# Degrees, hop biases, edge sizes and high parts moved between the engines of a two-graph GNN kernel

**Profiler page.** The page is one execution under the profiler, slowest core; times in us unless marked ns, Lnnn a source line. Parts: engine busy times, 40 slices in busy tenths (PEclk is TensorE's granted clock), DMA queues, the critical chain, the costliest instruction groups (busy, mean ns, idle before and its releaser), DMA issues.

```text
span 132.5 us, 2772 instructions; the slowest of 8 cores (127.7 to 132.5 us)
## 1 busy us (share of the span) xinstructions
PE 119.5 (90%) x789; PEld 109.0 (82%) x789; DVE 94.3 (71%) x263; ACT 58.9 (44%) x123; POOL 21.7 (16%) x31
## 2 busy tenths in 40 slices
PE   4967999999789989999999999999999999999900
PEld 4955989788489889999988987787899999999900
DVE  1405344815999998849999799688798954749962
ACT  2641121359999654001124695262818406550360
POOL 4000000000000000002122000000025968920440
PEclk9997556999999999959999999999999999999997
DMA  3899998400002975630000000000000000000045
GB/s 82 196 283 311 306 319 164 49 0 2 0 0 62 278 272 184 203 121 0 0 0 5 0 2 0 0 0 5 2 0 0 5 2 0 0 5 0 0 150 169
DMA packets 7282, 10.53 MB, mean 79 GB/s; under 512 B 475, under 2 KB 3940, under 8 KB 7268
## 3 DMA queue, kind: packets, MB, share of 16 engines
q1 hardware_dynamic: 6836, 9.84, 25.3%
q10 hardware_dynamic: 432, 0.52, 1.6%
HBM read 9.31 MB, written 1.05 MB: 78 GB/s over the span
## 4 chain that ended last, share of the span: by engine, by line
PE 66%; DVE 12%; issue 8%; DMA 4%; ACT 3%; SPq 2%; POOL 1%; DVEq 1%; POOLq 1%; ACTq 0%
PE banks L267 61%; DMA bk_in<-L_gnn_bk 4%; PE banks L279 3%; DVE attn L864 2%; DVE big_lo L794 1%; SPq L201 1%; DVE two_lo L794 1%; PE banks L323 1%; POOL rstd L1260 1%; ACT attn L623 1%; DVE stats L949 1%; DVE xw L922 1%; DVE inc_t L875 1%; ACT two_hi L563 1%; DVE mean_var L944 1%
## 5 line engine op out<-in xcount | busy, mean ns | idle before, releaser
L1260 POOL TENSOR_TENSOR rstd<-var,minus_half 128x2 f32<-128x2 f32 x12 | 8.5, 706 | 105.0 <-DVE var L953 105.0
L267 PE MATMUL banks<-two_hi,big_hi 128*128 128x258 f32 x32 | 9.4, 294 | 2.0 <-ACT si_row L563 1.2
L563 ACT ACTIVATE two_hi<-x 128x256 fp32r<-128x256 f32 x8 | 3.3, 419 | 17.1 <-DVE x L959 17.1
L267 PE MATMUL banks<-one_hi,big_hi 128*128 128x256 f32 x32 | 9.8, 307 | 0.0
L267 PE MATMUL banks<-one_lo,big_hi 128*128 128x256 f32 x32 | 9.6, 300 | 0.0
L267 PE MATMUL banks<-one_hi,big_lo 128*128 128x256 f32 x32 | 9.6, 300 | 0.0
L267 PE MATMUL banks<-w_hi,big_hi 128*128 128x256 f32 x32 | 9.5, 296 | 0.0
L267 PE MATMUL banks<-w_hi,big_lo 128*128 128x256 f32 x32 | 9.0, 283 | 0.0
L267 PE MATMUL banks<-w_lo,big_hi 128*128 128x256 f32 x32 | 9.0, 283 | 0.0
L563 ACT ACTIVATE one_hi<-xw 128x256 fp32r<-128x256 f32 x16 | 6.0, 411 | 6.8 <-DVE xw L1008 3.5
L267 PE MATMUL banks<-two_hi,big_lo 128*128 128x258 f32 x32 | 9.0, 281 | 0.0
(11 more groups left out here) (146 smaller groups left out, 390.3 us busy)
## 6 DMA issues: line engine op xcount, KB each, us to landing
adj_in<-adjt SPq DMA_DIRECT2D x4, 512.0 KB, 9.4
adj_in<-adj SPq DMA_DIRECT2D x2, 1024.0 KB, 6.4
x_in<-x SPq DMA_DIRECT2D x2, 512.0 KB, 11.8
out<-xw SPq DMA_DIRECT2D x4, 256.0 KB, 2.1
xw<-L_gnn_Wk SPq DMA_DIRECT2D x4, 128.0 KB, 4.1
attn<-xt SPq DMA_DIRECT2D x2, 256.0 KB, 6.7
attn<-L_gnn_W SPq DMA_DIRECT2D x1, 512.0 KB, 7.3
adj_in<-L_gnn_W SPq DMA_DIRECT2D x1, 512.0 KB, 3.7
```

The lines of the kernel that those rows point to most:

```text
L267: last = nc.tensor.matmul(to, left, right, start=(start and t == 0), stop=(stop and t == len(terms) - 1))
L563: nc.scalar.activation(dst, src, ACT.Copy, scale=scale).then_inc(signal, 1)
L1260: nc.gpsimd.tensor_tensor(rstd[n][g][:, b], var[n][g][:, b], minus_half[:, b], ALU.pow).then_inc(rstd_done[n][g], 1)
```

**Timings so far.**

| what | before |
|---|---|
| time, median of 2 runs | 133.8 us (133.67 to 133.93) |
| the profiled execution's own time | 134.08 us |
| its span on the slowest core (core 2) | 132.5 us |
| spans of the 8 cores | 127.7 to 132.5 us |
| mean granted TensorE clock of the cores | 0.931 to 0.981 |
| PE busy | 119.5 us (90%) |
| VectorE (DVE) busy | 94.3 us (71%) |
| ScalarE (ACT) busy | 58.9 us (44%) |
| GpSimd (POOL) busy | 21.7 us (16%) |

**Computes.**

```python
# layer 0: attention, two hops
e = leaky_relu(sj[None, :] + si[:, None] + ab, 0.2)
alpha = adj * exp(e)
transition = alpha / (alpha.sum(-1) + 1e-12)
H, Xk = 0, x
for k in range(3):
    H = H + Xk @ Wk[k] + bk[k]
    Xk = transition @ Xk
x = layernorm(x + relu(H))
# layer 1: hypergraph convolution, twice
def conv(x, W, b):
    H = (adj != 0)
    Dn = 1 / (H @ adj[0, :])          # node degrees
    Be = 1 / H.sum(axis=0)            # edge sizes
    return Dn * (H @ (Be * (H.T @ (x @ W.T)))) + b
h = layernorm512(relu(conv(x, W1, b1))) * gamma + beta
x = layernorm(x + (conv(h, W2, b2) + x))
```

**Change tried.**

- Degrees: no matmuls. VectorE multiplies `adj != 0` by the first row of `adj` (loaded across the partitions) and sums along the row, one pass for each of the 8 node blocks; the inverses are made for each graph.
- Edge sizes: ScalarE sums `inc_t` along its rows, one pass for each of the 8 edge blocks; the column of ones is no longer used in the edges of x.
- Hop biases: the three rows are loaded across the partitions, summed on GpSimd, and added on GpSimd to the projected `xw` of each graph.
- Epsilon: `bn_aggr` gets a third triple beside the two of `bn_stats`, with count 0, mean 0 and epsilon times the width; the separate additions go.
- High parts of `alpha`, of the second graph's x and of `Wk[2]` are made on GpSimd instead of ScalarE. All four blocks of `xw` of the first graph are copied out on ScalarE instead of VectorE.
- Hop one goes by output block, with inverses of the row sums for each pair of blocks; the loads and the step lists of all engines have new orders.

```diff
-            def degrees():
-                pe.wait_ge(v_done[1], V_FIRST + NB - 1)
-                for g in range(G):
-                    pe.wait_ge(inc_t_done[g], NB)
-                    pe.wait_ge(w_steps[g], 2)
-                    for r in range(NB):
-                        last = product(bank_deg[:, r, g, :], [(at(inc_t[g], e, r), w_col[g][:, e, :])
-                                                              for e in range(NB)])
-                last.then_inc(dn_steps, 1)
...
+            def degree(g, *blocks):
+                dve.wait_ge(w_row_loaded[g], DMA)
+                for c in blocks:
+                    nc.vector.scalar_tensor_tensor(adj_in[g][:, c, :], adj_in[g][:, c, :], 0.0, w_row[g][:, :],
+                                                   ALU.not_equal, ALU.mult, accum_out=deg[g][:, 0, c:c + 1]
+                                                   ).then_inc(dn_steps[g], 1)
...
+            def edge_sizes(g, *blocks):
+                for e in blocks:
+                    act.wait_ge(inc_t_done[g], e + 1)
+                    act.wait_ge(al_lo_done[g], NB)
+                    if e > 0:
+                        act.wait_ge(be_steps[g], e)
+                    nc.scalar.activation(attn[g][:, 2 - 2 * g, :], f32(inc_t[g][:, e, :]), ACT.Copy,
+                                         accum_out=be_count[g][:, e:e + 1]).then_inc(be_steps[g], 1)
...
-                    product(bank_xw[r], terms[:1], stop=False)
-                    hop_biases(r)
-                    product(bank_xw[r], terms[1:], start=False).then_inc(xw_ps[1], 1)
+                    product(bank_xw[r], terms).then_inc(xw_ps[1], 1)
...
+            def bias():
+                pool.wait_ge(bk_loaded, DMA)
+                for k in range(1, KS):
+                    nc.gpsimd.tensor_tensor(bias_row, bias_row, bk_rows[:, k, :], ALU.add).then_inc(bias_steps, 1)
+                    pool.wait_ge(bias_steps, k)
+
+            def add_bias(g):
+                pool.wait_ge(bias_steps, KS - 1)
+                pool.wait_ge(xw_done[g], NB)
+                ys = xw[g][:, :, D:2 * D]
+                nc.gpsimd.tensor_tensor(ys, ys, bias_row.rearrange("p (a c) -> p a c", a=1).to_broadcast([P, NB, D]),
+                                        ALU.add).then_inc(bias_done[g], 1)
...
+            def hi_of(dst, src, signal):
+                nc.gpsimd.tensor_scalar(dst, src, 1.0, 0.0, ALU.mult, ALU.add).then_inc(signal, 1)
...
+            def alpha_hi(g, j):
+                pool.wait_ge(alpha_done[g], j + 1)
+                hi_of(al_hi[g][:, j, :], attn[g][:, j, :], al_hi_done[g])
...
+            def epsilons():
+                nc.gpsimd.memset(stats_all[:, :, :, :, 6:8], 0.0).then_inc(eps_done, 1)
+                nc.gpsimd.memset(stats_all[:, 0:3:2, :, :, 8:9], EPS_LN * D).then_inc(eps_done, 1)
+                nc.gpsimd.memset(stats_all[:, 1:2, :, :, 8:9], EPS_LN * HID).then_inc(eps_done, 1)
...
-            def add_eps(n, g, pair):
-                dve.wait_ge(ln_steps[n][g], LN_MEANS[pair])
-                nc.vector.tensor_scalar(var[n][g][:, PAIR[pair]], mean_var[n][g][:, PAIR[pair], 1], EPS_LN, None,
-                                        ALU.add).then_inc(ln_steps[n][g], 1)
...
-            keep_warm(8)
             zero_banks()
-            project_first(0, 0, 1, 2, 3)
-            project_first(1, 0, 1, 2, 3)
+            project_first(0, 2)
+            project_first(0, 0)
+            keep_warm(8)
+            project_first(1, 2)
+            project_first(1, 0)
             vector_columns()
-            add_hop_biases()
-            project_first(2, 0, 1)
-            score_columns()
-            project_first(2, 2, 3)
-            project_y2(0, 0, 1, 2, 3)
-            project_xw(0, 1)
+            project_first(2, 0)
+            score_weights()
+            project_first(0, 1)
+            score_constant()
+            project_y2(0, 0)
+            project_y2(0, 1)
+            project_y2(0, 2)
+            project_y2(0, 3)
+            project_first(1, 1)
+            project_first(2, 1)
+            project_y2(1, 0)
             transpose_si(0)
```

More of the change, by code:

```diff
@@ L74, in gnn_resnorm @@
         rowsum, rowinv = sb2("rowsum", [P, NB]), sb2("rowinv", [P, NB])
[L75 to L79, removed]
+        w_row = si_row
+        deg = sb2("deg", [P, 3, NB])
+        dn = sb2("dn", [P, NB])
+        be_count, be_safe, be = (sb2(n, [P, NB]) for n in ("be_count", "be_safe", "be"))
+        stats_all = sb("stats", [P, 3, G, NB, 9])
+        stats = [[stats_all[:, n, g, :, :] for g in range(G)] for n in range(3)]
         mean_var = [sb2(f"mean_var{n}_", [P, NB, 2]) for n in range(3)]
-        var = [sb2(f"var{n}_", [P, NB]) for n in range(3)]
         rstd = [sb2(f"rstd{n}_", [P, NB]) for n in range(3)]
@@ L160, in gnn_resnorm @@
-        v_done, v_hi_done, v_lo_done, sum_done, res_done = (
-            sem2(n) for n in ("v_done", "v_hi_done", "v_lo_done", "sum_done", "res_done"))
-        ln_steps = [sem2(f"ln{n}_steps") for n in range(3)]
+                              "z_ps", "ht_ps", "hw_ps", "y_ps"))
+        xt_lo_done, y2_hi_done, y2_lo_done, score_cols = (
+            sem2(n) for n in ("xt_lo_done", "y2_hi_done", "y2_lo_done", "score_cols"))
+        xt_hi_done = sem2("xt_hi_done")
+        lrelu_steps, exp_done, alpha_done, al_lo_done, xw_done = (
+            sem2(n) for n in ("lrelu_steps", "exp_done", "alpha_done", "al_lo_done", "xw_done"))
@@ L163, in gnn_resnorm @@
+        al_hi_done = sem2("al_hi_done")
+        row_steps, v_done, v_hi_done, v_lo_done, sum_done, res_done = (
+            sem2(n) for n in ("row_steps", "v_done", "v_hi_done", "v_lo_done", "sum_done", "res_done"))
+        stats_done, mean_done = sem2("stats_done"), sem2("mean_done")
+        eps_done = sem("eps_done")
         ln_shift_done = sem2("ln_shift_done")
-        rstd_done = [sem2(f"rstd{n}_done") for n in range(3)]
+        rstd_done = sem2("rstd_done")
         x1_done, x1_hi_done, x1_lo_done, x1_b2_done = (
@@ L197, in load_next_xt, with load_wb @@
                     sp.dma_start(xt_raw[1][:, k, :], xt[1, k * P:(k + 1) * P, :]).then_inc(xt_loaded[1][0], DMA)
[L199 to L204, removed]
+            def load_wb(k, half):
+                sp.dma_start(wb_raw[:, k, half * D:(half + 1) * D], Wk[1 - half, k * P:(k + 1) * P, :]
+                             ).then_inc(wb_loaded[2 if k else half], DMA)
@@ L205, in small_loads, with load_vec, load_ab @@
+            def load_vec():
                 sp.dma_start(vec[0:2 * DB, :], aw.rearrange("(q p) b -> q (p b)", p=P)).then_inc(vec_loaded, DMA)
                 sp.dma_start(vec[2 * DB:3 * DB, :], bv.rearrange("(q p) -> q p", p=P)).then_inc(vec_loaded, DMA)
[L207 to L214, removed]
+            def load_ab():
+                sp.dma_start(ab_in[:, :], ab.rearrange("(a b) -> a b", b=1)).then_inc(ab_loaded, DMA)
@@ L216, in load_x, with load_adjt @@
+            def load_adjt(g, half):
+                b = slice(half * NB // 2, (half + 1) * NB // 2)
+                sp.dma_start(adj_in[g][:, b, :], adjt[g, half * N // 2:(half + 1) * N // 2, :]
+                             .rearrange("(r p) c -> p r c", p=P)).then_inc(adjt_loaded[g][half], DMA)
             def load_x(g):
@@ L234, in store @@
                              y[g][:, first:last, :]).then_inc(stored, DMA)
[L236 to L240, removed]
+            load_wb(0, 0)
+            load_wb(0, 1)
+            load_wvt()
+            load_vec()
+            load_wb(1, 0)
+            load_wb(1, 1)
+            load_wa()
+            load_ab()
             load_next_xt()
-            load_adjt(0)
-            load_adjt(1)
+            load_adjt(0, 0)
+            load_adjt(0, 1)
+            load_adjt(1, 0)
+            load_bk()
             load_x(0)
+            load_adjt(1, 1)
+            load_rows()
+            load_adj(0)
+            load_w_row(0)
             load_x(1)
[L246 to L251, removed]
+            load_w_row(1)
             load_adj(1)
[L253 to L256, removed]
+            load_w1()
+            load_w2()
             store(0, 0, 2)
@@ L333, in project_y2 @@
                 if g == 1 and 0 in blocks:
-                    pe.wait_ge(xt_hi_done[1], DB)
                     pe.wait_ge(xt_lo_done[1], DB)
                     pe.wait_ge(score_cols[0], 2)
-                pe.wait_ge(wa_hi_done, 2)
-                pe.wait_ge(wa_lo_done, 2)
+                if g == 0 and 0 in blocks:
+                    pe.wait_ge(xt_lo_done[0], 3)
+                for done in (wa_hi_done, wa_lo_done, score_w_hi_done, score_w_lo_done):
+                    pe.wait_ge(done, 1)
                 for r in blocks:
@@ L343, in project_y2 @@
                             pe.wait_ge(lrelu_steps[0], 1)
+                    if g == 0 and r == 2:
+                        pe.wait_ge(vcols_done, 2)
                     product(bank_y2[r][:, 0:DA], [t for k in range(DB) for t in three(
```

(213 more changed lines are left out.)

535 lines of the change are left out of this document (246 added, 289 removed).

**Outcome.** Run time went up by 7.2%.

The changed kernel is slower: 143.6 us (median of 11 runs, 142.2 to 145.0) against 134.1 us in the runs made beside it (median of 10). The ratio is 1.072, with a 95% interval of 1.065 to 1.079. The forecast was 127.5 us.

A forecast was written before the change was run, and what follows sets the result against it. TensorE, busy for 90% of the span, was taken to bound the kernel. From 133.8 us, gains of 8.6 us less 2.3 us given back to VectorE made 127.5 us, range 124.0 to 131.2 us.

The forecast's parts named there:

- Degrees: 5.3 us: 32 two-column TensorE matmuls, 3.6 us, and the half clock right behind them, 1.7 us, both go: 5.3 us gained.
- Hop biases: 2 us: Eight TensorE matmuls, about 1.5 us, and the first four's 1.5 us operand wait, taken together as 2 us gained.
- Score chain: 1 us, as GpSimd now makes the high parts: TensorE's waits of 1.2 us for the score row and 0.8 us for a low part; 1 us gained.
- VectorE takes back 2.3 us: Eight added VectorE passes, about 6 us, fall between 50 and 90 us, where it is full; 2.3 us given back.
- Epsilon out of the last chain: 0.3 us: Taking epsilon out of the last chain gains 0.3 us.
- Slower at the most by stalls in VectorE: VectorE paces 50 to 90 us, hops stall at half clock: 135.4 us; slower by over 2%, chance 0.07.

**Why the prediction was wrong.**

The forecast was 127.5 us, and faster; measured was 143.6 us, 7.2% slower.

**The main cause, which the forecast did not have.** While GpSimd works on a tile in SBUF, two kinds of VectorE operations wait until it is done: a `tensor_scalar` from SBUF to SBUF, and an operation with two inputs in SBUF. The change put long GpSimd passes beside just such operations, where TensorE waits for their output. It moved two passes for each graph over all of x1 (1.05 and 2.4 us) from 102 us and later to 72.7 us, and added two bias adds of 2.7 us at 42 us. In the changed kernel's trace two x1 operations of 0.4 us took 3.44 us and two low parts of 0.4 us took 3.80 us, the pairs ending 0.2 and 0.3 us behind a GpSimd pass. With the passes over x1 made later, and nothing else changed, the changed kernel took 140.2 us and its ratio to the kernel before fell from 1.072 to 1.041. With the bias add cut to 2 of 256 columns as well it fell to 1.008 (136.3 us). The other way round, the kernel before with only the passes over x1 made early went to 1.052 (1.042 to 1.061). The Trainium skill, SBUF — State Buffer, section "Who interferes with whom", describes this as a port pair that VectorE and GpSimd share and lock for a whole instruction: it names `tensor_scalar` in its two-port modes and operations with two SBUF inputs. The trace agrees: those are the two kinds that grew, while an operation on a PSUM bank and an SBUF tile kept its 0.4 to 0.5 us under the bias adds, and a reciprocal from SBUF to SBUF its 0.17 us.

**What these passes do not explain.** With both groups of them out of the way the changed kernel was level with the kernel before or just behind (ratios 1.008 and, again, 1.010), and with thin degree passes as well at 1.000 (0.985 to 1.016). The forecast's 127.5 us would have been 0.953. So some 5 points of the 12 between forecast and result are gains that did not come, and the steps below show part of them. One is in no step: at the start of the edges of x TensorE waits 2.75 us for a low part of x1, against 0.3 us before the change. That wait is over before GpSimd's passes over x1 start, and it stayed at 2.7 to 2.8 us in every variant of the changed kernel, also with the GpSimd passes out of the way and the degree passes thin. Its cause stays open.

**"Degrees: 5.3 us".** This was 3.6 us of narrow matmuls plus 1.7 us for the half clock behind them. With 8 of the 32 matmuls the kernel before became 2.4 us faster (131.7 against 134.1 us), where 24 matmuls (2.6 us) and the clock (1.7 us) were 4.3 us. In the traced run the granted clock between 50 and 60 us was 1.00 on all eight cores, against 0.66 to 0.83 before. The mechanism was right, and the term mis-sized: TensorE caught up with VectorE and waited about 2.1 us more for it. In the changed kernel the half clock was back at once behind TensorE's new waits. The granted clock was 0.57 from 52 to 56 us, after a wait of 2.8 us, and 0.50 from 80 to 84 us, after a stretch of 4 us in which TensorE was busy for 1.2 us.

**"Hop biases: 2 us".** This was for matmuls of a row of ones with the biases, and a wait of 1.5 us in front of them. The wait did go, but the first projection started at 6.5 instead of 5.1 us, as it now waited 2.0 us for another high part. And the biases came back as GpSimd's bias adds, which the forecast gave no price in its sum. Cutting those adds to 2 of 256 columns was worth 3.3 points, about 4.4 us: the term has the wrong sign.

**"Score chain: 1 us, as GpSimd now makes the high parts".** No gain shows. Of TensorE's two waits in hop one before the change, 1.2 us for the score row went, but the 0.8 us for a low part of alpha became 1.1 and 1.2 us. With only the high parts of alpha moved to GpSimd the kernel before took 138.3 us, ratio 1.028; the other half of the step, the projections spread between, was not tried alone. An engine that was idle 84% of the time looked free, and was not, since its copies and VectorE's products and low parts shut each other out.

**"VectorE takes back 2.3 us".** The operations that were added were priced rightly (0.69 us each, measured 0.68). With the degree passes cut to 2 of 512 columns the changed kernel gained 2.2 points (about 2.9 us), and without the GpSimd passes about 1 point, within a wide interval, so for them 2.3 us was of the right size. What failed is the assumption that all other operations keep their durations: VectorE's busy time rose by 12.2 us, and the four groups `x`, its low part, `inc` and `inc_t` alone grew by 9.5 us (2.7, 3.1, 1.8 and 1.8 us, from eight operations each).

**"Epsilon out of the last chain: 0.3 us".** No gain shows. From TensorE's last matmul starting to the end of the span it is 6.8 us before and 6.9 us after; alone it was not tried.

**"Slower at the most by stalls in VectorE".** The counter-case named GpSimd's high parts and bias adds and gave them a chance of 7%, but as slower operations of GpSimd's own, not as ones that stop VectorE. At that price 135.4 us was the worst it could see. The rows that could have warned were in the trace of the kernel before. GpSimd's passes there, and then VectorE's operations beside them:

```profile
102.27 1.05 POOL L1266 TENSOR_SCALAR x_b<-x 128x1024 f32<-128x1024 f32 x1
...
113.30 1.05 POOL L1266 TENSOR_SCALAR x_b<-x 128x1024 f32<-128x1024 f32 x1
```

```profile
102.37 0.68 DVE L949 BATCH_NORM_STATS2 stats<-attn 128x6 f32<-128x512 f32 x1
...
113.44 1.19 DVE L794 TENSOR_TENSOR one_lo<-xw,one_hi 128x256 fp32r<-128x256 f32 x1 [2.20 <-POOL one_lo L1247]
```

A low part from two SBUF inputs took 1.19 us instead of 0.42. The statistics, with a single input in SBUF, kept their 0.68 us.

**What to carry to other kernels.**

Before work goes to GpSimd, list what VectorE does at that time. In these traces its operations with one input in PSUM ran beside GpSimd at their usual time, and so did a reciprocal and the layer norm's statistics, which read one SBUF tile. A `tensor_scalar` from SBUF to SBUF, and an operation with two inputs in SBUF, waited for the GpSimd instruction to end, even with four elements a partition. So an idle GpSimd is free only beside the first kinds, and a long pass belongs there. Here the place of two passes was worth 3.1 points, with nothing left out, and the length of two others 3.3. In a profile the sign is an operation whose mean went up though the diff does not touch it, with few instructions in a stretch that is "fully busy".

**What the runs showed that was not expected.**

- The 128x4 `tensor_scalar` on VectorE took 2.37 us instead of 0.17 us, for the whole length of a 2.39 us GpSimd pass.
- The hold-up goes both ways. GpSimd's 128x512 copy, 0.62 us alone, took 0.92 us when it started while VectorE was inside a low part with two SBUF inputs, and `wa_hi`, with the same shape, 1.06 us.
- Thirty-two matmuls of two columns took 0.11 us each, nearly the 0.12 us of a 256-column matmul at full clock. With a quarter of them the half-clock stretch behind them was absent on all eight cores of the traced run.
- Moving two passes for each graph on an engine that was idle there, with no instruction added anywhere, cost 5.2%.
